# The last two normalisations of a batch behind the next batch's first maxima, in a two-layer decoder kernel

## The diff under test

For every batch but the last, `f_norm` of the last two tiles leaves the end of the batch's list. It goes into the list of the following batch, right behind `a_score` 0, marked so that it runs with the counters of its own batch; the step `weight` 3 follows it there. The last batch keeps its own order at the end.

```diff
 def schedule(b):
 
-    steps = (WARM_UP if b == 0 else []) + [("a_begin",), ("weight", 3)]
+    steps = (WARM_UP if b == 0 else []) + [("a_begin",)]
     for i in range(len(GROUPS) + 2):
...
         if i < len(GROUPS):
             steps.append(("a_score", i))
+        if i == 0:
+            steps += [("last", ("f_norm", NSUB - 1, t)) for t in range(2)] * (b > 0) + [("weight", 3)]
         if 1 <= i <= len(GROUPS):
             steps += [("a_turn", i - 1, 2), ("a_turn", i - 1, 3)]
...
         later += [(9 if last else 10, ("f_scale", s)),
-                  (32, ("f_out", s, 0)), (33, ("f_out", s, 1)), (35, ("f_norm", s, 0)), (36, ("f_norm", s, 1))]
+                  (32, ("f_out", s, 0)), (33, ("f_out", s, 1))]
+        if not last or b == B - 1:
+            later += [(35, ("f_norm", s, 0)), (36, ("f_norm", s, 1))]
...
-    return [(b + 1, step[1]) if step[0] == "next" else (b, step) for step in steps]
+    return [(b + {"next": 1, "last": -1}[step[0]], step[1]) if step[0] in ("next", "last") else (b, step) for step in steps]
```

## The computation

```python
x = _layernorm(x + _L0_attn_ref(x, ...))        # stage a: causal attention, 16 heads of 32
x = _layernorm(x + _L0_xattn_ref(x, ctx, ...))  # stage b
x = _layernorm(x + _L0_ffn_ref(x, ...))         # stage c
x = _layernorm(x + _L1_attn_ref(x, ...))        # stage d
x = _layernorm(x + _L1_xattn_ref(x, ctx, ctx))  # stage e
x = _layernorm(x + _L1_ffn_ref(x, ...))         # stage f: 512 -> 2048 -> 512, quantised
...
def _layernorm(x, axis=-1, eps=1e-05):
    m = jnp.mean(x, axis=axis, keepdims=True)
    v = jnp.var(x, axis=axis, keepdims=True)
    return (x - m) / jnp.sqrt(v + eps)
```

## Where the time went without the edit

| | before |
|---|---|
| time, median of 3 runs | 2645.75 us (2642.97 to 2647.72) |
| the profiled execution's own time | 2642.88 us |
| its span | 2641.1 us |
| TensorE matmuls busy | 2361.5 us (89%) |
| VectorE busy | 1578.6 us (60%) |
| ScalarE busy | 1245.1 us (47%) |
| GpSimd busy | 686.4 us (26%) |
| chain that ended last | PE 65%, DVE 20%, ACT 9%, issue 5% |

### Its profile

One profiled execution on the slowest core, in us unless ns is written; L12 is line 12 of the kernel. 1 busy time (PEld: TensorE's weight loads), 2 busy tenths in 40 slices (PEclk: granted clock), 3 DMA queues, 4 the chain that ended last, 5 costly groups with the idle time before them and its releaser, 6 DMA issues.

```text
span 2641.1 us, 37005 instructions
## 1 busy us (share of the span) xinstructions
PE 2361.5 (89%) x12984; PEld 1311.0 (50%) x13000; DVE 1578.6 (60%) x3101; ACT 1245.1 (47%) x2870; POOL 686.4 (26%) x989
## 2 busy tenths in 40 slices
PE   7889999988988999998898999988899799999867
PEld 3655544445465644344546554444455555444344
DVE  4664634468776461547877655165786746515588
ACT  5753312268674422127857341222886723122396
POOL 0002321037301232013720213101480021310266
PEclk9999999999999999999999999999999999999888
DMA  8001100010300200001030110001003010100000
GB/s 296 17 10 51 48 16 32 0 49 4 115 18 10 71 29 17 32 8 41 9 126 2 48 33 28 32 17 49 1 9 126 2 57 23 44 1 1 0 1 33
DMA packets 58987, 99.41 MB, mean 38 GB/s; under 512 B 13364, under 2 KB 13748, under 8 KB 58296
## 3 DMA queue, kind: packets, MB, share of 16 engines
q1 hardware_dynamic: 58808, 97.06, 11.1%
HBM read 88.66 MB, written 8.39 MB: 37 GB/s over the span
## 4 chain that ended last, share of the span: by engine, by line
PE 65%; DVE 20%; ACT 9%; issue 5%; POOL 0%; DMA 0%; DVEq 0%; ACTq 0%; POOLq 0%; SPq 0%
PE psum L392 22%; PE psum L386 17%; DVE neg_max L1091 5%; PE psum L486 4%; PE psum L470 3%; PE psum L536 2%; DVE f_a L1098 2%; DVE turned L1141 2%; PE psum L778 2%; ACT xT L825 1%; PE psum L750 1%; DVE f_top L1376 1%; DVE f_g L1366 1%; PE psum L556 1%; ACT f_z L993 1%
## 5 line engine op out<-in xcount | busy, mean ns | idle before, releaser
L386 PE MATMUL psum<-xT,weights 128*128 128x512 f32 x1152 | 508.9, 595 | 16.6 <-DMA weights<-in_a_k 10.3
L386 PEld LDWEIGHTS psum<-xT,weights 128*128 128x128 f32 x1152 | 214.9, 191 | 265.7 <-issue 246.6
L392 PE MATMUL psum<-weights,mixed 128*128 128x512 f32 x768 | 338.7, 596 | 0.0
L797 ACT ACTIVATE prob<-psum,neg_max 128x128 f32<-128x128 f32 (+3 forms) x512 | 264.5, 542 | 122.8 <-DVE neg_max L1091 122.8
L392 PE MATMUL psum<-weights,xT 128*128 128x512 f32 x640 | 288.8, 595 | 2.4 <-DVE recip L1279 1.6
L1414 POOL TENSOR_SCALAR var<-stats 128x1 f32<-128x1 f32 x192 | 61.5, 320 | 789.4 <-DVE stats L1042 789.4
L1091 DVE TENSOR_REDUCE neg_max<-psum 128x1 f32<-128x128 f32 (+3 forms) x512 | 210.9, 481 | 67.5 <-PE psum L475 39.5
L486 PE MATMUL psum<-ident,prob 128*128 128x128 f32 x1280 | 171.0, 276 | 75.6 <-DVE turned L1141 72.5
L1427 POOL TENSOR_TENSOR f_a<-f_a,f_z 128x256 f32<-128x256 f32 x256 | 199.3, 787 | 133.8 <-DVE f_a L1098 125.0
L392 PEld LDWEIGHTS psum<-weights,mixed 128*128 128x128 f32 x768 | 144.4, 191 | 179.6 <-issue 178.9
L1072 DVE TENSOR_TENSOR x<-psum,x 128x512 f32<-128x512 f32 x128 | 88.3, 690 | 225.3 <-PE psum L392 163.1
(11 more groups left out here) (242 smaller groups left out, 4056.9 us busy)
## 6 DMA issues: line engine op xcount, KB each, us to landing
xT<-in_xT SPq DMA_DIRECT2D x8, 1024.0 KB, 6.3
x<-in_x SPq DMA_DIRECT2D x8, 1024.0 KB, 7.8
out<-x SPq DMA_DIRECT2D x16, 512.0 KB, 2.8
weights<-in_a_k SPq DMA_DIRECT2D x4, 1024.0 KB, 5.4
weights<-in_a_q SPq DMA_DIRECT2D x4, 1024.0 KB, 5.0
weights<-in_a_v SPq DMA_DIRECT2D x4, 1024.0 KB, 5.0
w1f<-in_w SPq DMA_DIRECT2D x4, 1024.0 KB, 14.8
w2f<-in_w SPq DMA_DIRECT2D x4, 1024.0 KB, 17.3
```

The lines of the kernel that those rows point to most:

```text
L386: last = mm(bank[:, 0:n], weights[weight][:, c, heads(g)], rhs(c), start=(c == 0), stop=(c == C - 1))
L392: last = mm(bank, lhsT(c), weights[weight][:, c, :], start=(c == 0), stop=(stop and c == C - 1))
L797: last = run(sb["prob"][:, slot, o:o + keys], bank[:, o:o + keys], ACT.Exp, bias=sb["neg_max"][:, n, qc, j:j + 1], accum_out=sb["a_sum"][: ...
```

## On the chip

Change in run time: -0.43%.

| | before | after |
|---|---|---|
| time, median of 6 runs each | 2643.64 us (2642.89 to 2647.72) | 2634.19 us (2633.18 to 2634.83) |
| ratio, with its 95% interval | | 0.9957 (0.9946 to 0.9968) |
| span of the profiled execution | 2641.1 us | 2632.3 us |
| mean granted TensorE clock over that span | 0.975 | 0.977 |

The kernel is 9.45 us faster by the medians, which is 0.36%, and 0.43% faster by the ratio. The forecast was a gain of 5.25 us, counted from 2645.75 us, the median of the first three runs of before.

What follows compares the result with a forecast made beforehand. At a batch's end everything was taken to wait for VectorE, whose normalisations precede the next maxima. Three boundaries at 1.75 us, 5.25 us off 2645.75, gave 2640.5 us, with 2637 to 2644.5 in 8 of 10 cases.

Steps and rivals of the forecast that it cites:

- the maxima would start as soon as the last statistics are done: VectorE, first boundary: with the normalisations behind them, the maxima start at about 703.49 instead of 705.24, 1.75 us earlier.
- these 1.75 us would all come out of TensorE's waiting: TensorE before the second scores: 2.2 us of waiting for exponentials shrinks by 1.75 us, leaving about 0.45 us.
- the normalisations would fit into VectorE's wait for the first transposes: VectorE after the maxima: two normalisations of 0.5 us each fall into 706.2 to 707.2, while it would wait anyway.
- the store and the loads behind it: Store moves from about 705.3 to 707.2, weight and token loads behind it; both used only after the twenty score groups.
- the gain would be kept to the end of the batch: Behind the boundary TensorE runs on almost without a gap, so the 1.75 us should last to the batch's end.
- 1.75 us fits into it: TensorE's waits for exponentials at the boundary, 2.2 us together, were said to have room for the 1.75 us.
- The side on which it would have ended slower: Store 1.9 us later at each of three boundaries, and loads, on the path: 5.7 us lost, 2651.5 us; slower 0.05.

## Review

### Why the prediction was too small

**The main cause.** Between two batches, at a boundary, TensorE waits with the second group of the next batch's scores for the exponentials of the first group, and these wait for VectorE's maxima. With the two normalisations behind the maxima, the second scores started 1.75 us earlier. And TensorE's clock, which before the change had fallen to 0.50 of full speed at that point, stayed at 1.00, which was worth another 1.56 us. That is 3.31 us a boundary and 9.92 us in three, against 9.45 us between the medians. The forecast was 5.25 us (2640.5 us, range 2637 to 2644.5, measured 2634.19): it had the first part and not the second. It also counted from 2645.75 us, the median of three runs; six runs of the same kernel have 2643.64 us. So of the 6.3 us by which the forecast time was too long, 2.1 us are this start and 4.2 us the gain that it missed. That 9.92 and 9.45 lie so close is in part luck, since the changed kernel spread from 2628.95 to 2638.60 us in nine more executions.

**What held.** That the maxima would start as soon as the last statistics are done, 1.75 us earlier, held: from the start of the first scores they came at 2.44 us in place of 4.19, and the second group of scores at 7.20 in place of 8.95. That these 1.75 us would all come out of TensorE's waiting, and 0.45 us of it stay, held only in the sum: the waiting fell by 1.30 us, from 2.12 to 0.82, and 0.45 us came from the eight transposes ahead of the second scores, which now run in one piece right behind the matmuls ahead of them (one row of 1.04 us in place of two of 0.66). That the normalisations would fit into VectorE's wait for the first transposes held: they ran for 0.99 us behind the maxima, and the first copy followed them without idle time. That the store and the loads behind it, about 1.9 us later, would cost nothing held: the load of the fourth weight was issued 6.58 us after the first scores in place of 4.71, and when the kernel before had this load and those behind it delayed by some 14 us, a boundary changed by 0.03 us. That the gain would be kept to the end of the batch held: the stretch from the second boundary to the third took 571.46 us before and 571.57 after, the one from the third to the last stores 566.21 in both. The one from the first to the second took 575.18 and 571.28; a fall of the clock in the middle of that batch, shown at the end, is a part of this difference, and the changed kernel's trace has the same fall in its first batch.

**What failed.** The forecast took the wait of TensorE as the whole price, "1.75 us fits into it", and let the matmuls behind the wait keep their duration: what a shorter wait does to the clock stood in its sum with nothing, and was worth 1.56 us a boundary. The row of the second scores, which the forecast used for its start only, had the rest in its second column: eight matmuls of 32x512 in 2.09 us. A few rows on in the same timeline of before stand sixteen of half the width, as many columns in all:

```profile
718.15 1.15 PE L470 MATMUL psum<-a_k,a_q 32*128 32x256 f32 x16
```

The same work at 2.09 and at 1.15 us, 8 us apart, is a clock of 0.50 and of 1.00, and the granted clock says so: 0.50 from 710.00 to 712.10, 1.00 from 718.10 to 719.30, and 1.00 on the second scores after the change. At the first boundary the loss was 0.95 us on the scores and the rest, 0.6 us, on the four mask matmuls and the first transposes behind them (2.09 to 1.14; from the start of the second scores to the next projection 3.75 us before, 2.18 after).

**Why it is the clock, and the idleness ahead of it.** With the kernel before left as it was, but five useless matmuls in the gap ahead of the second scores, the scores took 1.14 us at a clock of 1.00, a boundary became 1.66 us shorter and the kernel took 0.998 of its time. With the loads of the kernel before moved away, so that no transfer ran beside the scores, they stayed at 2.09 us and 0.50, and the time stayed the same (ratio 1.0007, 0.9997 to 1.0016). With the change in place and TensorE held for 3.33 us, they went back to 2.09 us and 0.50, and the kernel took 2648.05 us against 2634.20 for the change beside it. So 1.75 us are the earlier start that the order on VectorE gives, and the other 1.56 us hang on what TensorE does ahead of the second scores. What it did before the change was to stand idle three times between 706.56 and 710.00, for 0.61, 0.25 and 1.26 us, with four transposes after each of the first two. With the normalisation of one tile only moved, the last gap was still 1.27 us, the two ahead of it were gone, and the clock stayed at 1.00. With the change in place and a single gap of 1.68 us it stayed at 1.00 too, at all three boundaries of the trace. A single gap of about 2.1 us, the three of before in sum, was not run, so whether their being broken up matters stays open.

The Trainium skill says in "TensorE: Matmul & The Clock Gate", section "What's actually happening", that the engine's clock has two levels, 1.2 and 2.4 GHz, and the granted 0.50 and 1.00 here agree. The same page of the Trainium skill, section "A second HAM failure mode: psum-queue depth-cycling", tells of a kernel in which frequent short idle spells between groups of matmuls made the clock go back and forth between its two levels. The traces here agree that short spells can be enough: the clock fell behind gaps of which the longest was 1.26 us, where a single one of 1.27 or 1.68 us at the same place left it up.

**The side on which it would have ended slower**, with the later store and loads on the path and 5.7 us lost, did not come about: the boundaries became shorter by all of the 1.75 and the 1.56 us.

### What to carry to other kernels

When a wait of TensorE is to be shortened, price the matmuls behind it too: read their durations and the granted clock of the stretch, and compare them with the same shape elsewhere in the trace, since a row that is twice as long as its like may be a second gain that comes with the first. Look at the small gaps in front of a large one too; moving work off the engine that feeds TensorE, or even a few useless matmuls in the gap, can be worth nearly as much as the wait itself (here 1.66 us a boundary by the useless matmuls, and 1.75 by the wait). And where the unchanged parts of a kernel vary by more than the effect, measure the changed stretch between two rows that bound it, as here 73.4 against 70.1 us, and only then the whole time.

### What the runs showed of the hardware that was not expected

A gap of one length can go either way. In the trace of before, one section of stage d (the second layer's attention) has the same gap of 1.44 us ahead of it in two batches, and runs at half speed in one of them only; timeline of TensorE, second batch and third batch:

```profile
1121.95 0.24 PE L651 MATMUL psum<-flow_eps,d_thin 128*32 128x2 f32 x8 [1.44 <-DVE d_blk L1081]
...
1123.19 3.48 PE L404 MATMUL psum<-d_kT,d_thin 128*32 128x512 f32 x16
...
1767.84 0.24 PE L651 MATMUL psum<-flow_eps,d_thin 128*32 128x2 f32 x8 [1.44 <-DVE d_blk L1081]
...
1769.00 1.92 PE L404 MATMUL psum<-d_kT,d_thin 128*32 128x512 f32 x16
```

The sixteen matmuls take 3.48 us there and 1.92 us here, with a granted clock of 0.66 in 1121.84 to 1126.84 us and 1.00 in 1769.31 to 1774.31. In the fourth batch the section took 3.53 us; in the trace of after it took 3.45 us in the first batch and 3.48 in the fourth, and 1.92 in the two between. So a gap by itself does not settle it, and what does is open. Such falls in parts that no change touched go with the steps between executions of one kernel: of 24 executions of before on one chip, 11 lie from 2642.36 to 2643.68 us with a mean granted clock of 0.975 to 0.977, and 10 from 2647.53 to 2649.03 us with 0.973 or 0.974. At the batch boundary the fall came every time instead, at all three boundaries, in the trace of the kernel before and in that of the same kernel with its loads delayed.
